# A graph layer's repeated-source search, moved from VectorE to ScalarE

**Profile.** How to read it: one execution, slowest core, us unless ns; L and a number is a source line. 1 busy time by engine, 2 the same in 40 slices (tenths; PEclk the granted TensorE clock), 3 DMA queues, 4 the chain that set the end, 5 groups by cost and what they waited for, 6 DMA issues and landing times.

```text
span 3620.4 us, 54733 instructions
## 1 busy us (share of the span) xinstructions
PE 3305.7 (91%) x18424; PEld 1158.9 (32%) x18473; DVE 3270.9 (90%) x3237; ACT 958.5 (26%) x1875; POOL 2001.5 (55%) x1329
## 2 busy tenths in 40 slices
PE   5999999999999999999999999999999999996654
PEld 1323333333233233332332332323323323323554
DVE  3999999999999999999999989999999999996998
ACT  2222222222222222222222222222222222221666
POOL 4565666656656656566566566565665655643000
PEclk9999999999999999999999999999999999998777
DMA  4801101101101001011011010110110110102998
GB/s 157 275 18 17 21 17 19 19 17 21 20 14 24 18 17 21 17 19 19 17 23 19 15 22 18 18 20 17 19 19 17 23 18 15 23 10 84 344 343 302
DMA packets 110379, 193.37 MB, mean 53 GB/s; under 512 B 14864, under 2 KB 78224, under 8 KB 110224
## 3 DMA queue, kind: packets, MB, share of 16 engines
q1 hardware_dynamic: 56256, 112.70, 9.3%
q0 software_dynamic: 47040, 48.21, 8.2%
q10 hardware_dynamic: 7056, 32.12, 2.2%
HBM read 112.68 MB, written 80.28 MB: 53 GB/s over the span
## 4 chain that ended last, share of the span: by engine, by line
PE 65%; DVE 21%; issue 11%; DMA 1%; DVEq 1%; ACT 1%; SPq 0%; POOL 0%; ACTq 0%; POOLq 0%
PE banks L760 17%; PE banks L780 15%; PE banks L752 10%; DVE arena L646 5%; PE banks L738 5%; DVE arena L633 5%; PE banks L827 4%; PE banks L820 4%; DVE arena L683 3%; DVE arena L638 2%; PE banks L747 2%; PE banks L832 2%; PE banks L835 2%; PE banks L824 1%; DVE arena L628 1%
## 5 line engine op out<-in xcount | busy, mean ns | idle before, releaser
L646 DVE TENSOR_TENSOR arena<-banks,RX 128x3072 f32<-128x3072 f32 x392 | 1312.9, 3349 | 16.5 <-PE banks L753 10.6
L369 POOL TENSOR_TENSOR arena<-arena 128x1024 f32<-128x1024 f32 x196 | 465.2, 2374 | 739.2 <-DVE arena L638 739.2
L760 PE MATMUL banks<-arena,W 128*64 128x512 f32 x3136 | 864.9, 630 | 0.0
L780 PE MATMUL banks<-arena,sum 128*32 128x512 f32 x4704 | 761.0, 605 | 0.1
L638 DVE TENSOR_TENSOR arena<-banks,RX 128x1536 f32<-128x1536 f32 x392 | 686.7, 1752 | 23.8
L633 DVE TENSOR_TENSOR arena<-banks,RX 128x1024 f32<-128x1024 f32 x392 | 477.7, 1219 | 176.4 <-PE banks L738 176.2
L786 PE MATMUL banks<-arena,W 128*32 128x512 f32 x1176 | 559.7, 598 | 0.0
L628 DVE TENSOR_TENSOR arena<-banks,RX 128x1024 f32<-128x1024 f32 x392 | 476.1, 1215 | 56.8 <-PE banks L738 55.0
L752 PE MATMUL banks<-RX,WT 64*128 64x512 f32 x784 | 447.1, 651 | 78.8 <-DVE arena L633 78.8
L371 POOL TENSOR_TENSOR arena<-arena 128x1024 f32<-128x1024 f32 x196 | 463.8, 2366 | 15.4
L753 PE MATMUL banks<-XT,WT 64*128 64x512 f32 x784 | 447.2, 651 | 0.0
(11 more groups left out here) (79 smaller groups left out, 3386.4 us busy)
## 6 DMA issues: line engine op xcount, KB each, us to landing
acc<-zeros SPq DMA_DIRECT2D x49, 640.0 KB, 9.4
arena<-acc SPq DMA_DIRECT2D x49, 640.0 KB, 5.5
out_dram<-arena ACTq DMA_DIRECT2D x49, 640.0 KB, 5.8
arena<-xT_dram SPq DMA_DIRECT2D x49, 512.0 KB, 6.0
rows<-srcT_dram SPq DMA_DIRECT2D x49, 256.0 KB, 3.1
arena<-xQ_dram SPq DMA_DIRECT2D x49, 128.0 KB, 6.1
G<-x_dram,icur POOLq DMA_INDIRECT x196
XI<-x_dram,icur POOLq DMA_INDIRECT x196
```

Of the source, the lines that this page charges most:

```text
L369: pool.tensor_tensor(q, PB[:, g:g + 2, 0, :], PB[:, g:g + 2, 1, :], ALU.add).then_inc(q_half, 1)
L646: dve.tensor_tensor(ZZ[:, h, :, :].rearrange("p (n k) e -> p n k e", n=2), high[:, 0:2, 0:T].rearrange("p n (k e) -> p n k e", k=1) .to_br ...
L760: last = pe.matmul(acc0[64 * q:64 * q + 64, 0:T], W000[:, 4 * s + i, :], PA[:, s % 2, i, :], start=(s == 0 and half == 0), stop=False)
L780: last = pe.matmul(acc1[32 * k:32 * k + 32, 0:T], sum4[:, 28 - 4 * s:60 - 4 * s], ZZ[:, s % 2, 3 * n + k, :], start=(s == 0 and n == 0), s ...
```

**Old kernel.**

- median of 3 runs: 3621.48 us
- profiled execution, time / span: 3622.37 us / 3620.4 us
- TensorE (PE) busy: 3305.7 us (91%)
- VectorE (DVE) busy: 3270.9 us (90%)
- ScalarE (ACT) busy: 958.5 us (26%)
- GpSimd (POOL) busy: 2001.5 us (55%)
- chain that ended last: PE 65%, DVE 21%, issue 11%
- mean granted TensorE clock: 0.966 of full speed

**Computes.**

```python
xj0, xj1 = _split(node_features[col])
m0, m1 = _tp(xj0, xj1, e0, e1, wm000, wm011, wm101, wm110)
d0, d1 = _lin(xj0, xj1, lm0, lm1)
msgs = _merge(m0 + d0, m1 + d1)
agg = jax.ops.segment_sum(msgs, row, num_segments=N)
a0, a1 = _split(agg)
x0, x1 = _split(node_features)
u0, u1 = _tp(x0, x1, a0, a1, wu000, wu011, wu101, wu110)
ud0, ud1 = _lin(x0, x1, lu0, lu1)
return node_features + _merge(u0 + ud0, u1 + ud1)
...
x = _layernorm(x + ref(x, ...), axis=-1)
```

**Patch.**

`same` is made by ScalarE as relu(1 - (row - source)^2), which is 1 where the whole numbers are equal and 0 elsewhere, in two steps through the new tile `apart`. The counts `dup` come from four copies of `prior` with an accumulated output. The row numbers are made as first_of x (source - dump row) + dump row with first_of = relu(1 - dup). ScalarE does the first two steps after it has evicted the accumulators in stage 0, the third at the end of stage 2 and the fourth at the end of stage 3. VectorE does none of it; it sets the constant `one` once.

```diff
-        "c_dump": (N + p[:, None], "float32"),
+        "c_dump": (np.stack([N + p, -(N + p)], 1), "float32"),
...
-        dump = sb("dump", [P, 1])
+        dump = sb("dump", [P, 2])
...
-        srcf = sb("srcf", [P, J])
...
+        apart = sb("apart", [P, J, P])
+        fsrc = sb("fsrc", [P, 2, J])
...
-        todump = sb("todump", [P, J])
+        first_of = sb("first_of", [P, J])
+        one = sb("one", [P, 1])
...
-        srcf_made, same_made, idx_step = sem("srcf_made"), sem("same_made"), sem("idx_step")
+        fsrc_made, apart_made, same_made = sem("fsrc_made"), sem("apart_made"), sem("same_made")
+        dup_made, first_made = sem("dup_made"), sem("first_made")
...
+            def repeats(b, step, first=False):
+                if step == 0:
+                    src = idx_all[:, bass.ds(b * (2 * J) + J, J)]
+                    act.activation(fsrc[:, 0, :], src, copy, scale=-1.0).then_inc(fsrc_made, 1)
+                    act.activation(fsrc[:, 1, :], src, ACT.Identity, bias=dump[:, 1:2]).then_inc(fsrc_made, 1)
+                    act.wait_ge(fsrc_made, b * 2 + 2)
+                    act.wait_ge(rows_in, b * 16 + 16)
+                    for j in range(J):
+                        last = act.activation(apart[:, j, :], rows[:, j, :], ACT.Square, bias=fsrc[:, 0, j:j + 1])
+                    last.then_inc(apart_made, 1)
+                elif step == 1:
+                    act.wait_ge(apart_made, b + 1)
+                    act.activation(same[:, :, :], apart[:, :, :], ACT.Relu, scale=-1.0, bias=one[:, 0:1]
+                                   ).then_inc(same_made, 1)
+                elif step == 2:
+                    act.wait_ge(prior_made, b + 1)
+                    for j in range(J):
+                        last = act.activation(apart[:, j, :], prior[:, j, :], copy, accum_out=dup[:, j:j + 1])
+                    last.then_inc(dup_made, 1)
+                else:
+                    act.wait_ge(dup_made, b + 1)
+                    act.activation(first_of[:, :], dup[:, :], ACT.Relu, scale=-1.0, bias=one[:, 0:1]
+                                   ).then_inc(first_made, 1)
+                    act.wait_ge(first_made, b + 1)
+                    if not first:
+                        act.wait_ge(scattered, b * 64)
+                    for j in range(J):
+                        last = act.activation(sidx[:, j:j + 1], fsrc[:, 1, j:j + 1], ACT.Identity,
+                                              scale=first_of[:, j:j + 1], bias=dump[:, 0:1])
+                    last.then_inc(sidx_made, 1)
             def acc_out(b):
...
                     if back and s == 0:
                         acc_out(t - 1)
...
+                        repeats(t - 1, 0)
+                        repeats(t - 1, 1)
+                    if back and s in (2, 3):
+                        repeats(t - 1, s, first)
...
-            act.wait_ge(pads_made, 1)
+            act.wait_ge(pads_made, 3)
+            act.wait_ge(consts_in, NCONST)
...
             acc_out(TILES - 1)
...
+            for step in range(4):
+                repeats(TILES - 1, step)
...
         def _(dve):
...
-            def repeats(b, step, first=False):
-                if step == 0:
-                    dve.tensor_copy(srcf[:, :], idx_all[:, bass.ds(b * (2 * J) + J, J)]).then_inc(srcf_made, 1)
-                    dve.wait_ge(srcf_made, b + 1)
-                    dve.wait_ge(rows_in, b * 16 + 16)
-                    for j in range(J):
-                        last = dve.tensor_scalar(same[:, j, :], rows[:, j, :], srcf[:, j:j + 1], None, ALU.is_equal)
-                    last.then_inc(same_made, 1)
-                elif step == 1:
-                    dve.wait_ge(prior_made, b + 1)
-                    dve.tensor_reduce(dup[:, :], prior[:, :, :], AX.X, ALU.add).then_inc(idx_step, 1)
-                    dve.tensor_scalar(todump[:, :], srcf[:, :], -1.0, dump[:, 0:1], ALU.mult, ALU.add
-                                      ).then_inc(idx_step, 1)
-                else:
-                    dve.wait_ge(idx_step, b * 3 + 2)
-                    dve.scalar_tensor_tensor(todump[:, :], dup[:, :], 1.0, todump[:, :], ALU.min, ALU.mult
-                                             ).then_inc(idx_step, 1)
-                    dve.wait_ge(idx_step, b * 3 + 3)
-                    if not first:
-                        dve.wait_ge(scattered, b * 64)
-                    dve.tensor_tensor(sidx[:, :], todump[:, :], srcf[:, :], ALU.add).then_inc(sidx_made, 1)
             def body(t, par, back, front):
...
-                    if back and s < 3:
-                        repeats(t - 1, s, isinstance(t, int) and t == 1)
...
+            dve.memset(one[:, :], 1.0).then_inc(pads_made, 1)
...
-            for step in range(3):
-                repeats(TILES - 1, step)
...
-            pe.wait_ge(pads_made, 2)
+            pe.wait_ge(pads_made, 3)
```

**Forecast.** TensorE and VectorE were taken to set the pace in turns, VectorE in the first two stages. 48 tiles x 2.4 us gave 115 us of gain, with some 2 us exposed in the last tile; likeliest 3505 us, range 3475 to 3570.

**After the run.** Faster: a run takes 2.5% less time than it did.

The changed kernel takes 3530.91 us (median of 4 runs, 3529.79 to 3532.82) against 3622.47 us of the kernel before in the same series; the ratio is 0.9749, 95% interval 0.9732 to 0.9765. It is 91.6 us faster. The profiled execution has a span of 3531.0 us, against 3620.4 us.

What follows compares the result with a forecast made beforehand.

Steps and rivals of the forecast that it cites:

- the engine that gives way: Edge loop: the repeated-source search leaves VectorE, busy 61.31 of 66.93 us in the traced tile.
- TensorE starves in the first stages and can follow: First two stages: VectorE is full, TensorE starves 2.0 us; its idle time and clock loss over three stages are 3.7 us.
- the later stages gain nothing: The five stages after the first three: already TensorE's, so they gain nothing.
- The gain of 2.4 us in each of 48 tiles: Edge loop: 2.4 us a tile, a little under 2.8 us for waits at new hand-overs; 48 tiles give 115 us.
- VectorE's three costliest groups: Repeated-source search on VectorE: its three costliest groups sum to 2.8 us in a tile, all of which leaves VectorE.
- The tile that the sum was read from: The traced tile of 66.93 us: TensorE busy 64.29 us, VectorE 61.31 us, ScalarE 15.77 us.
- the lower clock as room from which TensorE could follow VectorE: Second stage: granted clock of 0.81, worth about 1.7 us of TensorE time within the 3.7 us of room.
- ScalarE as the new home: ScalarE, busy 15.77 of 66.93 us, takes 5 to 6 us more; 5.72 us idle before a later eviction holds the delay.
- GpSimd gets the comparison later: GpSimd gets the comparison about 3 us later and fits it into waits for the third product.
- the way to slower that was named: Small ScalarE operations cost double, hold the one auxiliary bank; TensorE stalls 1 us or more a tile, about 3670 us; slower: 0.07.
- The exposed last tile: End of the loop: the last tile is exposed by some 2 us.

**Why the time fell by 91.6 us and not by 115.**

The forecast was 3505 us, with a range of 3475 to 3570 us; measured were 3530.9 us. (Its own terms, 115 us of gain and 2 us lost in the last tile, make 3508 us.) The direction and the engine that gives way were right. The gain in a tile and the cost of the last tile were mis-sized, and the gain lay in part elsewhere than the forecast had it.

**The main cause.** VectorE's comparison, about 1.1 us between the products of stage 0 and stage 1, held back the first product of stage 1. That left TensorE without work for 1.07 us in every tile, and in 20 of 46 tiles the granted clock fell to 0.50 for a few matmuls right behind it. With the comparison alone on ScalarE the kernel took 3549.9 us, 73.0 of the 91.6 us: every tile fell to 64.8 us, and none had the lower clock. (A small TENSOR_SCALAR after stage 1 also fell from 1204 to 219 ns in that run; sped up by itself it gained nothing, as told below.) With everything but the comparison moved it took 3584.0 us, 38.9 us less than before. In the other direction, 1.0 us of unrelated VectorE work put at that place in the changed kernel cost 43 us and brought 4 falls back, and after stage 6 it cost nothing that can be measured (3532.0 against 3530.9 us).

**That TensorE starves in the first stages and can follow** held. Its time outside matmuls fell from 2.64 to 1.39 us in a tile at the full clock, by 1.25 of the 1.33 us that the tile lost. The holes of the first stages are 0.87 us of that. That the later stages gain nothing did not hold: 0.38 us is a hole in the fourth stage.

**The gain of 2.4 us in each of 48 tiles** was mis-sized. It came from VectorE's three costliest groups, 2.8 us in a tile, added up as if each microsecond counted. The mean gain is 93.1 / 46 = 2.0 us. That the two are so close is partly luck, as 2.0 us is made of 1.33 us at the full clock and 0.69 us from the clock falls, and the 1.33 us comes from other places than the sum had it:
- After stage 0: 0.87 us at the full clock, for 1.1 us of VectorE.
- After stage 1: no gain for the largest operation. With the TENSOR_SCALAR alone issued earlier, where it took 230 ns and not 1204, the kernel took 3626.5 against 3622.9 us. VectorE came earlier to the third stage, and waited there for TensorE, which is full in it.
- After stages 1 and 2 together: 0.45 us, for about 2.1 us of VectorE. What goes with it is the hole of 0.38 us in stage 3, the fourth, behind the making of the row numbers.

**The tile that the sum was read from** was one of the 20 of 46 with a fall of the clock (67.2 us), and it was taken for all 48. The forecast counted the lower clock as room from which TensorE could follow VectorE by 2.8 us. It was a gain of its own, but in 20 tiles only: 20 x 1.59 = 32 us.

**ScalarE as the new home** held. The forecast was 5 to 6 us more in a tile, and it was 20.48 - 15.77 = 4.7 us. GpSimd gets the comparison later, as was foreseen at about 3 us: its mask starts 3.50 us after the accumulators' eviction instead of 0.18 us. With 1.3 us more of Square operations ahead of the comparison the time was 3531.6 us, so neither the one auxiliary bank nor GpSimd's later start was on the path. That rules out the way to slower that was named (double cost on ScalarE, stalls of the auxiliary bank, about 3670 us) for this part of the search; for the sums and the row numbers no run doubled the cost, but in a tile of the changed kernel none of TensorE's waits is for ScalarE. By the Trainium skill, "VectorE: DVE Perf Modes", section on the TRN2 errata, a ScalarE operation from SBUF to SBUF costs 224 cycles and one per element at 1.2 GHz, an estimate of 293 ns for 128 elements. The trace agrees for the copy of `prior` with 298 ns, but the Square, with a bias read from SBUF, takes 390 ns. What goes with the difference is the bias and not the whole numbers that the Square reads: of the two operations on the source numbers, 4 elements in a row, the one without such a bias takes 207 ns and the one with it 296 ns.

**The exposed last tile** was put at 2 us and costs 5.75 us. ScalarE runs all four steps, a wait of 1.37 us for GpSimd's mask among them, before its first result eviction, and TensorE stands 5.69 us there; before, it stood 0.59 us, as VectorE searched beside it. Another 1.9 us lies ahead of the first tile of this trace; the changed kernel with the doubled Squares, which has the same code up to that point, does not have it (127.52 against 129.44 us, and 127.56 us before).

**What to carry to other kernels.**

Where two engines hand banks to each other, a microsecond taken from one is worth what the other one waits for at that place: between two products with a hole of 1.07 us behind it, 0.87 us; ahead of a stage in which the other engine is full, nothing. Read the waits stage by stage: the gain is bounded by the holes and by what the clock gives back behind them. Compare several rounds of the loop before one is taken as typical: here 20 of 46 were longer by 1.59 us for the clock alone. When work leaves an engine in the loop, look also at the last round, where the new home has its old work to do behind it.

**What the runs showed of the hardware.**

- **The granted clock fell behind small holes.** TensorE was busy 96% of a tile (62.99 of 65.63 us), its longest hole there was 1.07 us, with one of 0.41 us close behind it, and in 20 of 46 tiles the granted clock was then 0.50: four matmuls took 1.98 and not 1.08 us, the level of 1.2 instead of 2.4 GHz. With a hole of 0.61 us in that place there was no fall; with 0.91 and 0.41 us there were 4, and with 1.07 and 0.41 us there were 9 or 20 by the variant. The falls come in a rhythm, though every tile of a trace has the same holes: at every second or third tile where there are 20, at every fourth to sixth where there are 9, at every eleventh to thirteenth where there are 4. What sets it, and why the same holes gave 9 in one variant and 20 in the other, is open. By the Trainium skill, "TensorE: Matmul & The Clock Gate", section What's actually happening, the clock has two states, 1.2 and 2.4 GHz, set by how busy the engine has been. The trace agrees on the two levels (0.50 and 1.00 in the windows of a tile), and in the loop the falls stand behind these holes alone.
- **A VectorE operation of 4 elements in a row took 1204 ns.** The TENSOR_SCALAR started at 1528.07 us and ended at 1529.15 us, and GpSimd's TENSOR_TENSOR, started at 1526.76 us with 2.37 us, ended at 1529.13 us. Issued while GpSimd was idle it took 230 ns. By the Trainium skill, "SBUF — State Buffer", section Who interferes with whom, copy and tensor_scalar can take a port pair that VectorE shares with GpSimd, and the later one waits for the whole instruction of the other, while tensor_reduce does not. The trace agrees: the TENSOR_REDUCE ahead of it took 0.68 us beside the same GpSimd operation, as it did with GpSimd idle after the last tile (0.69 us).
- **An accumulated sum on ScalarE is two instructions.** Each row of `prior` has a copy of 298 ns and an ACTIVATION_READ_ACCUMULATOR of 190 ns. They overlap in part: in the last tile the rows start 0.30 us apart.
- **A scale or a bias read from SBUF lengthens a ScalarE operation.** On 4 elements in a row it took 207 ns without and 296 ns with a bias from SBUF; on one element, with both the scale and the bias from SBUF, it took 375 ns.
